# Moving the LayerNorm front of the next tile ahead of the output copy of the current one

**Profile.** The page is one execution under the profiler, slowest core; times in us unless marked ns, Lnnn a source line. Parts: engine busy times, 40 slices in busy tenths (PEclk is TensorE's granted clock), DMA queues, the critical chain, the costliest instruction groups (busy, mean ns, idle before and its releaser), DMA issues.

```text
span 3031.0 us, 38922 instructions; the slowest of 8 cores (3005.8 to 3031.0 us)
## 1 busy us (share of the span) xinstructions
PE 1967.3 (65%) x16622; PEld 1580.5 (52%) x16622; DVE 861.3 (28%) x1041; ACT 558.8 (18%) x770; POOL 106.6 (4%) x210
## 2 busy tenths in 40 slices
PE   0121467785958677676768596776768586776767
PEld 0021355564746555555657475564657465555646
DVE  2111242323233242324141322324131332323241
ACT  0122230303021121203030211203030211212030
POOL 0000000000000000000000000000000000000000
PEclk9966678696968777786869576787869687887879
DMA  4456415041514233151405142341505152332413
GB/s 153 153 194 222 180 56 195 17 180 55 195 56 167 84 113 138 69 182 36 183 33 194 56 169 82 107 144 56 180 15 195 56 181 70 122 129 75 162 56 126
DMA packets 60798, 366.45 MB, mean 121 GB/s; under 512 B 7107, under 2 KB 8131, under 8 KB 26580
## 3 DMA queue, kind: packets, MB, share of 16 engines
q1 hardware_dynamic: 31828, 179.41, 17.7%
q0 software_dynamic: 28800, 184.56, 15.9%
HBM read 330.39 MB, written 33.55 MB: 120 GB/s over the span
## 4 chain that ended last, share of the span: by engine, by line
PE 57%; DMA 15%; DVE 10%; ACT 8%; issue 4%; DVEq 3%; ACTq 2%; SPq 1%; POOL 0%; POOLq 0%
PE psb L787 25%; DMA exbuf<-exscratch 9%; PE psb L737 6%; PE psb L702 5%; DMA y_f<-exw 5%; PE psb L839 4%; PE psa L694 4%; ACT koct L561 2%; ACT vdm L566 2%; PE psb L683 2%; ACTq L492 2%; PE psa L725 2%; PE psa L852 2%; DVE exbuf L299 1%; DVEq L216 1%
## 5 line engine op out<-in xcount | busy, mean ns | idle before, releaser
L787 PE MATMUL psb<-xe,exbuf 128*128 128x256 bf16 x8192 | 982.2, 285 | 129.7 <-DVE xe L463 69.3
L787 PEld LDWEIGHTS psb<-xe,exbuf 128*128 128x128 bf16 x8192 | 832.4, 102 | 282.5 <-issue 154.3
L737 PE MATMUL psb<-lat,wup_sb 128*128 128x256 bf16 x1024 | 184.8, 357 | 122.9 <-ACTq L492 122.9
L463 DVE TENSOR_TENSOR xe<-xnf,mrep 128x2048 bf16<-128x2048 bf16 x96 | 116.2, 1224 | 465.7 <-PE psb L787 461.9
L737 PEld LDWEIGHTS psb<-lat,wup_sb 128*128 128x128 bf16 x1024 | 122.7, 124 | 185.1 <-issue 147.5
L668 PE MATMUL psa<-idbf,exbuf 128*128 128x128 bf16 x512 | 47.0, 267 | 203.9 <-DVE exbuf L299 198.2
L694 PE MATMUL psa<-rT_sb,xnf 128*128 128x8 f32 x512 | 111.5, 361 | 79.4 <-DVEq L216 79.4
L694 PEld LDWEIGHTS psa<-rT_sb,xnf 128*128 128x128 f32 x512 | 110.4, 332 | 84.9 <-issue 84.9
L683 PE MATMUL psb<-id,xn_t 128*128 128x128 f32 x256 | 57.8, 420 | 148.7 <-ACTq L492 148.7
L471 DVE COPY y_f<-psb 128x2048 f32<-128x2048 f32 x16 | 36.7, 2291 | 411.6 <-PE psb L844 411.6
L668 PEld LDWEIGHTS psa<-idbf,exbuf 128*128 128x128 bf16 x512 | 42.5, 123 | 208.3 <-issue 208.2
(11 more groups left out here) (123 smaller groups left out, 1652.5 us busy)
## 6 DMA issues: line engine op xcount, KB each, us to landing
exbuf<-exscratch SPq DMA_DIRECT2D x128, 1024.0 KB, 5.6
exbuf<-exscratch POOLq DMA_DIRECT2D x128, 1024.0 KB, 8.5
y_f<-exw SPq DMA_DIRECT2D x64, 512.0 KB
x_t<-x POOLq DMA_DIRECT2D x32, 512.0 KB, 5.6
exscratch<-exbuf POOLq DMA_DIRECT2D x8, 2048.0 KB, 10.3
out<-outsb POOLq DMA_DIRECT2D x32, 512.0 KB, 7.3
y_f<-wq SPq DMA_DIRECT2D x8, 512.0 KB
y_f<-wo SPq DMA_DIRECT2D x8, 512.0 KB
```

The lines of the kernel that those rows point to most:

```text
L463: vector.tensor_tensor(out=re(xe[:, 2048 * (ex_i % 2):2048 * (ex_i % 2) + 2048], "p (cc t) -> p cc t", t=256), in0=src0, in1=m1.broadcast_ ...
L737: li = tensor.matmul(out=psb[:, 256 * gch:256 * (gch + 1)], lhsT=wup[:, 4096 * k + 128 * ch: 4096 * k + 128 * (ch + 1)], rhs=lat[:, 256 * ...
L787: li = tensor.matmul(out=pout(m), lhsT=exbuf[:, eb + 1024 * k + 128 * m: eb + 1024 * k + 128 * (m + 1)], rhs=xe[:, xb + 256 * k:xb + 256 * ...
```

**Timings so far.**

| what | before |
|---|---|
| time, median of 3 runs | 3019.15 us (3018.53 to 3019.96) |
| time of the profiled execution | 3032.56 us |
| its span, slowest core (3) | 3031.0 us |
| spans of the eight cores | 3005.8 to 3031.0 us |
| TensorE busy (matmuls) | 1967.3 us, 65% |
| VectorE busy | 861.3 us, 28% |
| ScalarE busy | 558.8 us, 18% |
| TensorE in the chain that ended last | 57% of the span |
| mean granted TensorE clock, core 3 | 0.779 |

**Reference program.**

```python
def _layernorm(x, axis=-1, eps=1e-5):
    m = jnp.mean(x, axis=axis, keepdims=True)
    v = jnp.var(x, axis=axis, keepdims=True)
    return (x - m) / jnp.sqrt(v + eps)
...
        q = x @ Wq + bq
        kv_latent = x @ Wdown + bdown
        kv = kv_latent @ Wup + bup
        q = q.reshape(B, T, H, Dh)
        kv = kv.reshape(B, T, H, 2 * Dh)
        k, v = jnp.split(kv, 2, axis=-1)
        q = apply_rope(q)
        k = apply_rope(k)
        att = jnp.einsum('bthd,btgd->bthg', q, k) / jnp.sqrt(jnp.float32(Dh))
        att = jax.nn.softmax(att, axis=-1)
        out = jnp.einsum('bthg,btgd->bthd', att, v)
        return out.reshape(B, T, D) @ Wout + bout
...
        logits = jnp.einsum('bsd,ed->bse', x, router_w) + router_b
        probs = jax.nn.softmax(logits, axis=-1)
        weights = jnp.max(probs, axis=-1)
        top1 = jnp.argmax(probs, axis=-1)
        y_all = jnp.einsum('bsd,eod->bseo', x, expert_w) + expert_b
        y = jnp.take_along_axis(y_all, top1[:, :, None, None], axis=2)[:, :, 0, :]
        out = y * weights[:, :, None]
...
    x = L0_attn_x          # (8, 4096, 1024) f32
    xn = _layernorm(x, axis=-1)
    x = x + _L0_attn_ref(xn, ...) + _L0_ffn_ref(xn, ...)
```

**Change tried.** The LayerNorm front of a tile (statistics on VectorE, inverse deviation on ScalarE, the negated product of mean and inverse deviation on VectorE) becomes three helper functions. For tile 0 they run ahead of the loop. For tile i+1 they are issued inside tile i: on VectorE after the last expert input and before the copy of the output sum, on ScalarE after the last attention eviction. The normalization itself (L522) keeps its place at the head of the ScalarE loop and waits for the new step `nnegb` of the tile before. The slot lists and the first-phase counts are renumbered to match. TensorE's and the DMA queues' programs are unchanged but for the numbers that they wait for.

```diff
--- before.py
+++ after.py
@@ -16,15 +16,15 @@
 
 T_SLOTS = ['xnT', 'router', 'q', 'prepA', 'prepB', 'lat', 'kv0', 'kv1', 'kv2', 'kv3',
            'vT0', 'qk0', 'vT1', 'qk1', 'av0', 'av1', 'expert', 'wout', 'yT']
-S_SLOTS = ['rinv', 'apply', 'den', 'qev', 'latev', 'kv0ev', 'kv1ev', 'kv2ev', 'kv3ev',
-           'vst0', 'extr0', 'vst1', 'exp0', 'extr1', 'exp1', 'of0', 'of1']
-V_SLOTS = ['stats', 'negb', 'xnev', 'lgev', 'router', 'indwev', 'mrep', 'qkb', 'vb0',
-           'vb1', 'xe0', 'xe1', 'sm0', 'sct0', 'pav0', 'sm1', 'sct1', 'pav1', 'yev',
-           'yadd']
+S_SLOTS = ['apply', 'den', 'qev', 'latev', 'kv0ev', 'kv1ev', 'kv2ev', 'kv3ev',
+           'vst0', 'extr0', 'vst1', 'exp0', 'extr1', 'exp1', 'of0', 'of1', 'nrinv']
+V_SLOTS = ['xnev', 'lgev', 'router', 'indwev', 'mrep', 'qkb', 'vb0',
+           'vb1', 'xe0', 'xe1', 'sm0', 'sct0', 'pav0', 'sm1', 'sct1', 'pav1',
+           'nstats', 'nnegb', 'yev', 'yadd']
 T_PER, S_PER, V_PER = len(T_SLOTS), len(S_SLOTS), len(V_SLOTS)
 P0_T = 4 + 64
-P0_S = 65
-P0_V = 53
+P0_S = 66
+P0_V = 55
 P0_SEX = 16 * 8
 
 
@@ -298,29 +298,38 @@
                         vector.wait_ge(smT, 4 + 8 * ex)
                     vinc(vector.tensor_copy(out=exbuf[:, 2048 * sr:2048 * (sr + 1)],
                                             in_=wstage[:]))
-            assert cV[0] == P0_V, cV[0]
+            assert cV[0] == P0_V - 2, cV[0]
             if phase0_only:
                 return
-            for i in range(nt):
-                xo = (i % 2) * 2048
-                vector.wait_ge(sx0 if i % 2 == 0 else sx1, 32 * (i // 2 + 1))
+
+            def ln_front(j):
+                xo2 = (j % 2) * 2048
+                vector.wait_ge(sx0 if j % 2 == 0 else sx1, 32 * (j // 2 + 1))
                 for g in range(2):
                     vector.bn_stats(out=stats[:, 12 * g:12 * g + 6],
-                                    in_=x_t[:, xo + 1024 * g:xo + 1024 * g + 512])
+                                    in_=x_t[:, xo2 + 1024 * g:xo2 + 1024 * g + 512])
                     vector.bn_stats(out=stats[:, 12 * g + 6:12 * g + 12],
-                                    in_=x_t[:, xo + 1024 * g + 512:xo + 1024 * g + 1024])
+                                    in_=x_t[:, xo2 + 1024 * g + 512:
+                                            xo2 + 1024 * g + 1024])
                 vector.drain()
                 for g in range(2):
                     vector.bn_aggr(out=mv[:, 2 * g:2 * g + 2],
                                    in_=stats[:, 12 * g:12 * g + 12])
                 vector.drain()
-                vinc()
-                vector.wait_ge(smS, sv(i, 'rinv'))
+
+            def negb_calc():
                 vector.scalar_tensor_tensor(
                     out=negb[:], in0=re(mv[:], "p (g two) -> p g two", two=2)[:, :, 0],
                     scalar=-1.0, in1=rinv[:], op0=ALU.mult, op1=ALU.mult)
                 vector.drain()
-                vinc()
+
+            ln_front(0)
+            vinc()
+            vector.wait_ge(smS, P0_S)
+            negb_calc()
+            vinc()
+            for i in range(nt):
+                xo = (i % 2) * 2048
                 vector.wait_ge(smT, tv(i, 'xnT'))
                 if i > 0:
                     vector.wait_ge(smT, tv(i - 1, 'lat'))
@@ -465,6 +474,14 @@
                                "p (cc t) -> p cc t", t=256),
                         in0=src0, in1=m1.broadcast_to([128, 8, 256]),
                         op=ALU.mult).then_inc(sxv, 1)
+                if i + 1 < nt:
+                    ln_front(i + 1)
+                vinc()
+                if i + 1 < nt:
+                    vector.wait_ge(smS, sv(i, 'nrinv'))
+                    vector.wait_ge(smS, sv(i, 'apply'))
+                    negb_calc()
+                vinc()
                 vector.wait_ge(smT, tv(i, 'wout'))
                 if i > 0:
                     vector.wait_ge(smT, tv(i - 1, 'yT'))
@@ -504,18 +521,24 @@
                     sinc(scalar.copy(
                         out=exbuf[:, 8192 + 1024 * kd:8192 + 1024 * (kd + 1)],
                         in_=psa_bf[:, 1024 * (kd % 4):1024 * (kd % 4) + 1024]))
-            assert cS[0] == P0_S, cS[0]
+            assert cS[0] == P0_S - 1, cS[0]
             if phase0_only:
                 return
-            for i in range(nt):
-                xo = (i % 2) * 2048
-                scalar.wait_ge(smV, vv(i, 'stats'))
+
+            def rinv_calc():
                 scalar.activation(out=lnv[:],
                                   in_=re(mv[:], "p (g two) -> p g two", two=2)[:, :, 1],
                                   func=AF.Ln, bias=epsc[:, 0:1])
                 scalar.drain()
-                sinc(scalar.activation(out=rinv[:], in_=lnv[:], func=AF.Exp, scale=-0.5))
-                scalar.wait_ge(smV, vv(i, 'negb'))
+                scalar.activation(out=rinv[:], in_=lnv[:], func=AF.Exp, scale=-0.5)
+                scalar.drain()
+
+            scalar.wait_ge(smV, P0_V - 1)
+            rinv_calc()
+            sinc()
+            for i in range(nt):
+                xo = (i % 2) * 2048
+                scalar.wait_ge(smV, vv(i - 1, 'nnegb') if i > 0 else P0_V)
                 if i > 0:
                     scalar.wait_ge(smT, tv(i - 1, 'xnT'))
                 for g in range(2):
@@ -624,6 +647,10 @@
                                   ww=2, ol=16, aa=4, jl=2)[:, 1, a]
                         scalar.copy(out=dsto, in_=srco)
                 sinc()
+                if i + 1 < nt:
+                    scalar.wait_ge(smV, vv(i, 'nstats'))
+                    rinv_calc()
+                sinc()
             assert cS[0] == P0_S + nt * S_PER, cS[0]
 
         @block.tensor
@@ -919,8 +946,8 @@
                         exw_d[ex, 128 * (2 * sr + 1):128 * (2 * sr + 2), :])
             if phase0_only:
                 sync.wait_ge(smT, P0_T)
-                sync.wait_ge(smS, P0_S)
-                sync.wait_ge(smV, P0_V)
+                sync.wait_ge(smS, P0_S - 1)
+                sync.wait_ge(smV, P0_V - 2)
                 sync.wait_ge(sexp, P0_SEX)
                 sync.dma_start(out=out_d[0:128, :],
                                in_=maskb[:].bitcast(F32) if False else outsb[:, 0:1024]
```

**After the run.** The edit saved 5.4% of the run time.

The changed kernel takes 2864.79 us (median of 9 runs, 2856.09 to 2885.31; in the run at 2885.31 us the cores of one die show a lower granted clock than those of the other). The kernel before, run again beside it, takes 3023.07 us (median of 10). The ratio is 0.9463, with a 95% interval of 0.9442 to 0.9484: 158 us or 5.4% less. The predicted time was 2876 us with a range of 2848 to 2898 us.

A forecast was written before the change was run, and what follows sets the result against it. The prediction took the turn from one tile to the next, where TensorE waits for the next tile's normalized input, as the bound. 3019.15 - 142 = 2877 us; it predicted 2876 us, between 2848 and 2898.

The forecast's parts named there:

- the wait: TensorE, output transposes to next tile's transposes: idle 9.55 us at each of 15 boundaries; nearly all goes, 142 us.
- The moved chain: Statistics, inverse deviation and normalization, 6.95 us, fit under the last expert matmuls and output projection, where VectorE idled 25.05 us.
- The residual add beside the transposes: VectorE's 2.35 us add runs beside the next tile's transposes (3.65 us), over before VectorE is wanted for the next copy.
- the sum: Whole kernel: 3019.15 us before, less 142 us of TensorE's wait at tile boundaries, gives 2877 us.
- The clock: TensorE's granted clock at tile boundaries: gives or takes little; some 20 us more saved if it stays up or recovers sooner.
- The statement on when the clock falls: Tile boundary: granted clock falls from 1.00 to 0.75 around 1502 to 1504 us, after the pause before the output transposes.
- The way to the other side: Denser TensorE work gets the lower clock (0.5) about 19 us more per tile, ending about 3028 us; chance of slower 0.02.

**Why the prediction was right, and where it fell short.**

- **The main cause is the wait, and the forecast had it right.** Before, TensorE sat idle for 9.5 us at each of 15 tile boundaries, from the end of the output transposes until the next tile's input was normalized. With the change that wait is gone: 143 us on the core compared, of 154 us by which its span fell. The forecast said 15 x 9.5 = 142 us. With only the normalization put back behind the residual add, 81 us of wait came back and the kernel took 2950.82 us in place of 2864.79 us.
- **The moved chain is off the path, as forecast.** It was read as 6.95 us of work to be put where VectorE was idle for 25 us. It now ends 26.7 us before TensorE starts on its result, and with its statistics computed four times over the kernel took 2861.91 us, no more than without.
- **The residual add beside the transposes: only nearly free.** The forecast had it over (2.35 us) before VectorE is wanted again (3.65 us for the transposes). That held for transposes at the lower clock: where they took 2.9 us or more, TensorE's wait before the router matmuls was at most 4.98 us, as before. Where they took 2.0 us or less, VectorE ended its add later than they did, and that wait was 5.79 to 5.96 us. Over the run it rose from 79.4 to 88.6 us. This term, 9 us, was left out of the sum.
- **The clock was the term put too small.** The forecast gave it little in the central sum, since the pause before the output transposes and the stretch of router matmuls at the lower level both stay, and named 20 us as a possible gain. Both do stay. But the next tile's transposes no longer follow 9.5 us of idle time; they follow other transposes, and the clock rises within them. Their median fell from 421 to 273 ns, their total from 57.9 to 37.3 us: 20.6 us, of which the router wait takes 9 us back. With the gap of the kernel before filled by 72 unread transposes, its length unchanged, the same instructions came down to 34.4 us and the kernel to 2997.95 us from 3028.23 us, so it was TensorE's inactivity ahead of them that had slowed them.
- **The statement on when the clock falls was right, for most boundaries.** It said that the clock falls after the pause before the output transposes. Filling the 2.7 us pause before the output transposes with 18 unread transposes kept them at the upper level in all 128 tiles of the eight cores and took the changed kernel from 2864.79 to 2839.48 us. The pause doesn't cost the clock every time: without the filling they still ran wholly at the upper level in 33 of the 128.
- **The way to the other side didn't happen.** It had TensorE granted the lower clock for 19 us more of each tile for being denser; the mean granted clock rose instead, from 0.776 to 0.803 on the core compared, and no large group of matmuls took longer (the expert matmuls 978.2 us, before 978.9 us).
- **The sum.** 143 + 21 - 9 = 155 us against 154 us of that core's spans; the two terms that the sum left out have opposite signs and cancel in part. The forecast said 143 us less, and 158 us were measured. The clock's gain, less what the router wait takes back, is some 11 us of the 15 us between them. The other 4 us are as much as the time before itself moved, from 3019.15 us in its first three runs to 3023.07 us over all ten. The closeness is also partly luck: small changes in many other rows, among them a wait for the expert weights that grew by 4.4 us as a mean over the cores, cancel for the most part, and the forecast considered none of them.

The Trainium skill, "TensorE: Matmul & The Clock Gate", "Part 1: The HAM clock gate", says that a monitor lets half or all of the clock's pulses through by how busy TensorE has recently been. The runs agree: the same 16 transposes took 3.65 us after 9.5 us of idle time and 1.94 us after 8 us of transposes and 1.6 us of idle time.

**What to carry to other kernels.**

Where the first engine of a tile waits for a short chain on other engines that needs only data loaded long ago, look for an earlier place at which those engines are idle for longer than the chain lasts, and count the whole wait as the gain if nothing else ends there. Then look at what the gap did to TensorE's clock: work that stood behind the gap becomes faster too, and the next engine in line, here VectorE with the residual add, may take part of that back. Unread matmuls in a pause of 2.7 us that stayed were worth 25 us here. Size them by their rate at the upper clock: 40 of them left half of a gap of 9.5 us open and gained nothing (3028.26 us against 3025.62 us), and 72 of them gained 30 us.

**What the runs showed of the hardware.**

- A pause of 2.69 us after a long busy stretch was enough for the granted clock to fall from 1.00 to 0.50, during the pause or within the work behind it, but not every time: the 16 output transposes behind it took 2.0 us or less in 33 of 128 tiles of the changed kernel. With 0.57 us left of the pause it was 1.94 us in all 128.
- Right after idle time the clock can still read 1.00 and then fall under the first work: with 40 unread transposes and 5.10 us of idle time behind them it was 1.00 up to the next transposes and 0.51 once they ran. So the level at the start of a stretch doesn't tell the one at which the stretch runs.
- Sixteen 128x128 f32 transposes took 1.94 us at the upper level and 3.65 us at the lower.
- Adding 72 matmuls per tile that nobody reads made the kernel before 1.0% faster (ratio 0.9877 to 0.9921).
